# One matmul for the second norm, two own transposes, the bias sum on GpSimd, and a new order of the first loads and of the last image's norm

## The chip, the cores and the metric

The kernel runs on 8 cores of one Trainium2 chip. Every core runs the same program. The metric is the device time of the slowest core, in microseconds (us). Engines are called as in the profile: PE (TensorE), DVE (VectorE), ACT (ScalarE), POOL (GpSimd), SP (the queue that issues DMAs).

## What is computed

The input is 32 images of 32x32 positions with 192 channels. With `gn` a group norm over 32 groups of 6 channels, the reference is:

```python
x = x + moe(gn(x))       # softmax router, 2 of 4 experts, gelu, fc1 192 -> 4 x 48, fc2 4 x 48 -> 192
x = x + spiking(gn(x))   # two linear layers (192 -> 768 -> 192), each followed by a leaky unit:
# v = v + (x_t - v) / 2;  s = (v >= 1);  v = v * (1 - s);  the output is s, and t is the image
```

The scan of the leaky units runs over all 32 images in order, for every position and channel on its own.

## The kernel before

An image has 1024 tokens, 8 tiles of 128. The norms need sums over a whole image, so every core computes the expert layer for all 32 images and all 8 tiles. The spiking layers are split: each core does them for its own tile only (tile 0, since the host rolls the tiles core by core), for all 32 images in order.

The program is five lists of instructions written out by hand, one per engine, joined by semaphores. The outer loop runs over iterations i, the inner one over 9 slots. In iteration i the engines do fc1 of image i (slots 0 to 3, two tiles each, `fc1`, L334 and L336), the transposes and fc2 of image i-1 (slots 4 to 8, `transposes` L360 and L361, `fc2` L374 and L375), the residual sum of image i-1 on DVE (`residual`, L787), the statistics of image i+2 for the first norm (`channel_stats` L631, `group_norm1` L348, `read_groups1` L652, `mean_square1` L657, `minus_variance1` L661, `bounded_variance1` L666), and the second norm of image i-2: `group_norm2` (L385) sums over the partitions with a matrix of ones, DVE picks the groups (`pick_groups2` L684, `means2` L692), POOL takes the root (`inverse_root2` L938), ACT normalizes the own tile (`normalize_own` L550). `own_transposes` (L394 to L396) turns the own tile around; ACT copies it out (`keep_own` L541).

The spiking layers are done in groups q of two images, the last two groups of one image each. Tables give the slot of each step: `high` (ACT, L559) and `low` (DVE, L711, L712) split the tile in two float parts, `lif1` (PE, L420), `potential_inputs` (ACT, L572), `chain` (DVE, L796, L804, L805), `lif2` (PE, L436), `second` (DVE: `second_carry` L813, `second_potentials` L819, `second_spikes` L824, L827). `LAST_PLACES` holds the slots of the last three groups, and `gn2_slots` those of the second norm.

POOL does, per iteration and in this order, `inverse_root2`, `mix` (L954, eight products of gelu and expert weight), `sums_of_tiles` (L965 twice, L968: halves of the sums that DVE finishes with L678) and `inverse_root1` (L930, L932). In iterations 1 and 2 it also makes the low parts of the weights (L945 to L948). ACT makes the high parts in slot 8 of iterations 0 to 2 (`weights_high`, L488 to L496).

Waits that matter below: `fc2(t, p)` for odd p waits on `gn1_read`, since the result of `group_norm1` lies in the same bank; `sums_of_values` (L678) waits on POOL's halves; `warm_up` (L443) is a run of 12 matmuls whose result nobody reads.

## Time and profile before

| | us |
|---|---|
| median of 3 runs | 577.54 (577.17 to 578.09) |
| the profiled execution | 579.19 |
| its span on the slowest core, core 5 | 577.4 |
| spans of the 8 cores | 571.1 to 577.4 |
| PE busy | 558.7 (97%) |
| DVE busy | 521.2 (90%) |
| ACT busy | 367.8 (64%) |
| POOL busy | 313.6 (54%) |

A matmul in 32-bit floats shows as two records of PE (two passes), a transpose as one. Records of PE overlap, since each is shown up to its modelled end; the distance from one start to the next is what one costs in a row of them. The chain of waits shows those distances.

### The profile page before, as it was taken

Reading aid. Unit: us, or ns where it says so; the run is one execution under the profiler, and the core shown is the slowest. Engines: PE = TensorE matmul, PEld = TensorE weight load, DVE = VectorE, ACT = ScalarE, POOL = GpSimd, SP = SyncE. Lnnn points to the kernel's source line nnn. Section 1 sums busy time; section 2 is a strip of 40 time slices with the busy share of each in tenths; the row PEclk is TensorE's granted clock in tenths of the full one; section 3 lists DMA queues with packets and bytes.
Section 4 is the critical chain, followed back from the end, with each engine's and each line's share of the span. In section 5 each row is a group of like instructions: output and inputs, shape, how many; then the busy total and the mean of one; then the engine's idle time right before and its main releaser. Section 6 shows DMA issues by size and latency. Waiting matters only on the chain.

```text
span 577.4 us, 12304 instructions; the slowest of 8 cores (571.1 to 577.4 us)
## 1 busy us (share of the span) xinstructions
PE 558.7 (97%) x3838; PEld 546.5 (95%) x3838; DVE 521.2 (90%) x1703; ACT 367.8 (64%) x927; POOL 313.6 (54%) x492
## 2 busy tenths in 40 slices
PE   6889999999999999999999999999999999999995
PEld 6779999999999999999999999999999999999895
DVE  5648899999999999999999999999999999979776
ACT  2456775777767576776757667775757777675641
POOL 1327746675555567655556766555566655555620
PEclk8779999999999999999999999999999999999998
DMA  8933334423234343313434331333434132121000
GB/s 219 211 86 111 110 110 111 124 64 83 90 110 124 111 124 87 98 51 111 124 110 124 108 105 36 103 118 109 124 110 125 58 80 98 55 69 62 9 8 20
DMA packets 15740, 56.18 MB, mean 97 GB/s; under 512 B 2743, under 2 KB 8252, under 8 KB 12604
## 3 DMA queue, kind: packets, MB, share of 16 engines
q1 hardware_dynamic: 15676, 55.40, 33.9%
q8 instruction: 31, 0.51, 0.4%
q14 instruction: 33, 0.27, 0.2%
HBM read 52.25 MB, written 3.15 MB: 96 GB/s over the span
## 4 chain that ended last, share of the span: by engine, by line
PE 86%; DVE 4%; SPq 3%; DMA 2%; issue 2%; POOL 1%; ACT 1%; POOLq 0%; DVEq 0%
PE f_ps L374 15%; PE f_ps L375 14%; PE f_ps L334 13%; PE f_ps L336 13%; PE lif_ps L420 9%; PE lif_ps L436 7%; PE t_ps L360 4%; PE t_ps L361 4%; SPq L305 2%; DMA xT<-x_cols 2%; PE misc_ps L385 2%; PE f_ps L420 2%; POOL mixed L954 1%; DVE bn L631 1%; PE misc_ps L394 1%
## 5 line engine op out<-in xcount | busy, mean ns | idle before, releaser
L954 POOL TENSOR_TENSOR mixed<-gelu,mixed 128x192 f32<-128x192 f32 x256 | 138.2, 572 | 27.1 <-DVE mixed L774 27.0
L334 PE MATMUL f_ps<-fc_w,xT 96*128 96x196 f32 x512 | 130.5, 336 | 3.9 <-ACT xT L511 2.2
L374 PE MATMUL f_ps<-fc_main,hT_main 128*128 128x192 f32 x512 | 130.0, 335 | 0.6 <-ACT hT_tail L522 0.3
L336 PE MATMUL f_ps<-fc_w,xT 97*128 97x196 f32 x512 | 129.2, 333 | 0.0
L375 PE MATMUL f_ps<-fc_tail,hT_tail 68*128 68x192 f32 x512 | 125.9, 327 | 0.0
L938 POOL TENSOR_TENSOR rstd<-var,minus_half 128x2 f32<-128x2 f32 x32 | 22.4, 701 | 187.4 <-DVE var L705 187.4
L334 PEld LDWEIGHTS f_ps<-fc_w,xT 96*128 96x128 f32 x512 | 90.9, 193 | 5.5 <-ACT gelu L506 2.8
L336 PEld LDWEIGHTS f_ps<-fc_w,xT 97*128 97x128 f32 x512 | 93.1, 193 | 0.0
L375 PEld LDWEIGHTS f_ps<-fc_tail,hT_tail 68*128 68x128 f32 x512 | 91.0, 191 | 0.0
L631 DVE BATCH_NORM_STATS2 bn<-xT 96x6 f32<-96x512 f32 x128 | 79.9, 676 | 11.0 <-DMA xT<-x_cols 11.0
L374 PEld LDWEIGHTS f_ps<-fc_main,hT_main 128*128 128x128 f32 x512 | 84.3, 191 | 4.1 <-issue 3.3
L511 ACT ACTIVATE xT<-xT,shift,rstd 96x1024 f32<-96x1024 f32 x64 | 79.5, 1244 | 9.5 <-POOL shift L932 9.5
L787 DVE TENSOR_TENSOR x<-f_ps,xs 128x384 f32<-128x384 f32 x128 | 70.3, 550 | 16.4 <-PE f_ps L375 16.3
L965 POOL TENSOR_TENSOR halves<-x 128x384 f32<-128x384 f32 x64 | 76.8, 1218 | 4.4 <-DVE x L787 4.4
L530 ACT ACTIVATE squares<-x 128x768 f32<-128x768 f32 x64 | 54.2, 847 | 28.3 <-DVE x L787 28.2
L505 ACT ACTIVATE logits<-f_ps 128x8 f32<-128x8 f32 x128 | 22.3, 174 | 76.9 <-PE f_ps L336 76.9
L506 ACT ACTIVATE gelu<-f_ps 128x384 f32<-128x384 f32 x128 | 62.2, 487 | 0.0
L360 PE MATMUL t_ps<-ident,mixed 128*128 128x128 f32 x256 | 61.5, 273 | 0.0
L361 PE MATMUL t_ps<-ident,mixed 128*68 128x128 f32 x256 | 61.3, 273 | 0.0
L673 DVE TENSOR_REDUCE sums<-squares 128x32 f32<-128x768 f32 x64 | 59.1, 944 | 0.5
L521 ACT ACTIVATE hT_main<-t_ps 128x256 f32<-128x256 f32 x128 | 48.8, 382 | 12.3 <-PE t_ps L361 12.1
L436 PE MATMUL lif_ps<-w_parts,spikes 128*128 128x192 f32 x384 | 51.6, 284 | 3.0 <-DVE spikes L805 3.0
(103 smaller groups left out, 1131.6 us busy)
## 6 DMA issues: line engine op xcount, KB each, us to landing
xT<-x_cols SPq DMA_DIRECT2D x32, 768.0 KB, 7.4
xs<-x_rows SPq DMA_DIRECT2D x32, 768.0 KB, 4.8
out<-result SPq DMA_DIRECT2D x32, 96.0 KB, 4.3
w_raw<-w_t SPq DMA_DIRECT2D x1, 576.0 KB
u<-w_t SPq DMA_DIRECT2D x1, 384.0 KB
u<-w_t SPq DMA_DIRECT2D x2, 192.0 KB
fc_w<-fc_cat SPq DMA_DIRECT2D x2, 73.5 KB
fc_main<-fc_rows SPq DMA_DIRECT2D x1, 96.0 KB
```

Of the source, the lines that this page charges most:

```text
L334: nc.tensor.matmul(f1_out[p % 2][:, a, :], cols[0:CUT, 0, tile], fc1_w[0:CUT, 0, :], start=True, stop=False)
L336: last = nc.tensor.matmul(f1_out[p % 2][:, a, :], cols[:, 1, tile], fc1_w[:, 1, :], start=False, stop=True)
L360: nc.tensor.transpose(bank[:, P * a:P * a + P], tile[:, 0:P], ident[:])
L361: last = nc.tensor.transpose(bank[0:TAIL + E, 2 * P + P * a:2 * P + P * a + P], tile[:, P:CE], ident[:])
L374: nc.tensor.matmul(f2_out[p % 2][:, a, :], hT_main[:, tile], fc2_main[:], start=True, stop=False)
L375: last = nc.tensor.matmul(f2_out[p % 2][:, a, :], hT_tail[:, tile], fc2_tail[:], start=False, stop=True)
L436: last = nc.tensor.matmul(lif_ps[:, 0:C], spikes[:, m, n, :], w2_parts[:, m, part, :], start=m == 0 and part == 0, stop=m == M - 1 and par ...
L511: last = nc.scalar.activation(place, place, ACT.Identity, bias=shift1[:, g:g + 1], scale=rstd1[:, g:g + 1])
L631: last = nc.vector.bn_stats(bn1[:, g, h, :], cols[0:CUT, g, half])
L787: nc.vector.tensor_tensor(x1[:, tiles, :], f2_out[p % 2], xs[t % ROW_RING][:, tiles, :], ALU.add)\
L954: last = nc.gpsimd.tensor_tensor(mixed[i % 2][:, j, 0:C].rearrange("p (e u) -> p e u", e=E), gelu[i % 2][:, j, :].rearrange("p (e u) -> p ...
L965: nc.gpsimd.tensor_tensor(halves[:, 2 * h:2 * h + 2, :], x1[:, PAIRS * h:PAIRS * h + 2, :], x1[:, PAIRS * h + 2:PAIRS * h + 4, :], ALU.add)
```

## The change

On PE, `group_norm2` becomes one matmul with 128 columns in place of two with 64 that were summed, and `own_transposes` does two transposes, not three. DVE then picks and adds twice as many elements in `pick_groups2` and `means2`. The second half of the turned tile now holds channels 64 to 191 as they are; `low` writes its difference to partitions 0 to 63 from partitions 64 to 127, and the host's mask follows.

`second_carry` goes from DVE to POOL, as a plain sum of state and bias that `second_potentials` halves. The three steps of the first norm behind the copy stand in slots 6 and 7, read the matmul's result where it lies, and `gn1_read` is signalled by the third of them and no longer by the copy.

At the start: the columns of image 0 come in two loads and are normalized in two halves; rows of ones are set by POOL, not DVE; the loads of image 3's columns and image 1's rows stand ahead of the spiking weights; PE waits for the fc2 weights alone; six matmuls of `warm_up` follow fc1 of image 0; the weights' high parts are made in iterations 1 and 2, their low parts in 2 and 3. At the end, the second norm of image 31 and `high` of the last group come earlier, `low` of the last but one and the two remaining chains of group 14 later.

```diff
 LAST_PLACES = (
-    dict(high=(-1, 7), low=(-1, 8), lif1=((0, 4), (0, 5), (0, 6)), chain=(((0, 6), (1, 1)), ((0, 7), (1, 1))),
+    dict(high=(-1, 7), low=(-1, 8), lif1=((0, 4), (0, 5), (0, 6)), chain=(((0, 6), (1, 2)), ((0, 7), (1, 2))),
...
-    dict(high=(0, 7), low=(0, 8), lif1=((1, 1), (1, 1)), chain=(((1, 5),), ((1, 5),)), lif2=((1, 6),), second=((1, 6),)),
-    dict(high=(1, 3), low=(1, 3), lif1=((1, 5), (1, 5)), chain=(((1, 7),), ((1, 7),)), lif2=((1, 8),), second=((1, 8),)),
+    dict(high=(0, 7), low=(1, 0), lif1=((1, 1), (1, 1)), chain=(((1, 5),), ((1, 5),)), lif2=((1, 6),), second=((1, 6),)),
+    dict(high=(1, 1), low=(1, 3), lif1=((1, 5), (1, 5)), chain=(((1, 7),), ((1, 7),)), lif2=((1, 8),), second=((1, 8),)),
...
-    return (4, 4, 7) if i < images else (5, 5, 7) if i == images else (0, 2, 3)
+    return (4, 4, 7) if i < images else (5, 5, 7) if i == images else (0, 1, 1)
...
-                (ident[:], identity), (gmask[:], group_mask),
             ):
                 sp.dma_start(dst, src).then_inc(first_in, 16)
             load_cols(1)
             load_cols(2)
+            for dst, src in (
+                (ident[:], identity), (gmask[:], group_mask),
+                (fc2_main[:], fc2_rows[0:P]), (fc2_tail[0:TAIL], fc2_rows[P:C]), (fc2_tail[TAIL:TAIL + E], fc2_b),
+            ):
+                sp.dma_start(dst, src).then_inc(fc2_in, 16)
             load_rows(0)
+            load_cols(3)
+            load_rows(1)
...
             def group_norm2(t):
...
-                for h in range(2):
-                    last = nc.tensor.matmul(misc_ps[:, 0:2 * GROUPS], ones[:],
-                                            sums2[:, h, :, :].rearrange("p k g -> p (k g)"), start=h == 0, stop=h == 1)
-                last.then_inc(gn2_done, 1)
+                nc.tensor.matmul(misc_ps[:, 0:4 * GROUPS], ones[:], sums2[:].rearrange("p h k g -> p (h k g)"),
+                                 start=True, stop=True).then_inc(gn2_done, 1)
...
             def own_transposes(t):
...
-                nc.tensor.transpose(misc_ps[:, P:2 * P], x1[:, 0, C - P:C], ident[:])
-                nc.tensor.transpose(misc_ps[0:TAIL, P:2 * P], x1[:, 0, P:C], ident[:]).then_inc(x1T_written, 1)
+                nc.tensor.transpose(misc_ps[:, P:2 * P], x1[:, 0, C - P:C], ident[:]).then_inc(x1T_written, 1)
...
+                    if (i, slot) == (0, 3):
+                        warm_up(WARM_UP // 2, lif_ps)
...
+            def normalize_first():
+                act.wait_ge(rstd1_ready, 1)
+                for h in range(2):
+                    for g in range(2):
+                        place = xT[0][0:CUT, g, S // 2 * h:S // 2 * h + S // 2]
+                        last = nc.scalar.activation(place, place, ACT.Identity, bias=shift1[:, g:g + 1],
+                                                    scale=rstd1[:, g:g + 1])
+                    last.then_inc(first_xhat if h == 0 else xhat_ready, 1)
...
-                    if slot == 8 and 0 <= i < 3:
-                        weights_high(i)
+                    if (i, slot) == (1, 8):
+                        weights_high(0)
+                    if (i, slot) == (2, 8):
+                        weights_high(1)
+                        weights_high(2)
...
-                nc.vector.tensor_copy(gstat1[:], gn1_out.rearrange("p (g k) -> p g k", g=2))\
-                    .then_inc(gn1_read, 1)
...
+                means = gn1_out.rearrange("p (g k) -> p g k", g=2)[:, :, 0]
+                land("gmean1", nc.vector.tensor_copy(gmean1[:], means))
...
+                land("square1", nc.vector.tensor_tensor(square1[:], means, gmean1[:], ALU.mult))
...
+                nc.vector.scalar_tensor_tensor(var1[:], gn1_out.rearrange("p (g k) -> p g k", g=2)[:, :, 1], -GN_EPS,
+                                               square1[:], ALU.add, ALU.add).then_inc(gn1_read, 1)
...
-                land("carry2", nc.vector.scalar_tensor_tensor(carry2[:], v2[:], 0.5, half_b2[:], ALU.mult, ALU.add))
...
+                nc.vector.scalar_tensor_tensor(u2[:], carry2[:], 0.5, lif_ps[:, 0:C], ALU.mult, ALU.add)\
+                    .then_inc(y_read, 1)
...
+                nc.gpsimd.tensor_tensor(carry2[:], v2[:], b2_rows[:], ALU.add).then_inc(carry2_ready, 1)
...
+                second_carries(i, range(0, 4))
                 if 0 <= i - 2 < T:
                     inverse_root2(i - 2)
                 if 0 <= i < T:
                     mix(i)
+                second_carries(i, range(4, SLOTS))
                 if 0 <= i - 1 < T:
                     sums_of_tiles(i - 1)
...
-    mask[C:] = mask[P:C]
+    mask[P:] = mask[C - P:C].copy()
```

Three places in the order of instructions. The first is SP's queue at the start of the program, before and then after; `xT<-x_cols` are columns of an image, `xs<-x_rows` its rows, `u<-w_t` and `w_raw` the spiking weights, `half_b` and `b_rows` the biases.

```order
L277 DMA xT<-x_cols 96x2048 x2
L284 DMA xs<-x_rows 128x1536
L305 DMA fc_main<-fc_rows 128x192
L305 DMA fc_tail<-fc_rows 64x192
L305 DMA fc_tail<-fc_b 4x192
L305 DMA u<-w_t 128x768
L305 DMA u<-w_t 64x768 x2
L305 DMA w_raw<-w_t 128x6x192
L305 DMA half_b<-b 128x6x1
L305 DMA half_b<-b 128x192
L284 DMA xs<-x_rows 128x1536
L277 DMA xT<-x_cols 96x2048 x2
```

```order
L307 DMA fc_tail<-fc_b 4x192
L290 DMA xs<-x_rows 128x1536
L283 DMA xT<-x_cols 96x2048
L290 DMA xs<-x_rows 128x1536
L317 DMA u<-w_t 128x768
L317 DMA u<-w_t 64x768 x2
L317 DMA w_raw<-w_t 128x6x192
L317 DMA half_b<-b 128x6x1
L317 DMA b_rows<-b 128x192
L283 DMA xT<-x_cols 96x2048
```

The columns of image 3 moved from behind the two bias loads to ahead of the spiking weights; those of image 4 stayed behind.

The second place is DVE in slots 5 to 8 of an odd iteration in the middle of the program, before and after; `x<-f_ps,xs` is `residual`, `gstat`, `gmean`, `square` and `var` are the first norm's, `carry`, `u`, `v` and `result` are `second`'s.

```order
L787 TENSOR_TENSOR x<-f_ps,xs 128x384
L774 TENSOR_TENSOR mixed<-top,denom 128x8x4
L813 SCALAR_TENSOR_TENSOR carry<-v,half_b 128x192
L787 TENSOR_TENSOR x<-f_ps,xs 128x384
L819 TENSOR_TENSOR u<-lif_ps,carry 128x192
L652 COPY gstat<-f_ps 96x4
L824 SCALAR_TENSOR_TENSOR v<-u 128x192
L827 SCALAR_TENSOR_TENSOR result<-u,own_x 128x192
L787 TENSOR_TENSOR x<-f_ps,xs 128x384
L657 TENSOR_TENSOR square<-gstat 96x2
L661 SCALAR_TENSOR_TENSOR var<-gstat,square 96x2
L787 TENSOR_TENSOR x<-f_ps,xs 128x384
```

```order
L820 TENSOR_TENSOR x<-f_ps,xs 128x384
L807 TENSOR_TENSOR mixed<-top,denom 128x8x4
L820 TENSOR_TENSOR x<-f_ps,xs 128x384
L844 SCALAR_TENSOR_TENSOR u<-carry,lif_ps 128x192
L683 COPY gmean<-f_ps 96x2
L688 TENSOR_TENSOR square<-f_ps,gmean 96x2
L692 SCALAR_TENSOR_TENSOR var<-f_ps,square 96x2
L850 SCALAR_TENSOR_TENSOR v<-u 128x192
L853 SCALAR_TENSOR_TENSOR result<-u,own_x 128x192
L820 TENSOR_TENSOR x<-f_ps,xs 128x384
L697 TENSOR_SCALAR var<-var 96x2
L820 TENSOR_TENSOR x<-f_ps,xs 128x384
```

The carry is gone from between the first two residual sums, and the product and the sum of the first norm moved ahead of the third.

The third place is DVE at the end, from the last residual sum (image 31), before and after; `x1n_lo` and `x1n` are `low`.

```order
L787 TENSOR_TENSOR x<-f_ps,xs 128x384
L711 TENSOR_TENSOR x1n_lo<-x1T,x1n 128x128
L712 TENSOR_TENSOR x1n<-x1T,x1n 64x128
L673 TENSOR_REDUCE sums<-squares 128x32
L813 SCALAR_TENSOR_TENSOR carry<-v,half_b 128x192
L673 TENSOR_REDUCE sums<-squares 128x32
L678 TENSOR_REDUCE sums<-halves 128x32
L819 TENSOR_TENSOR u<-lif_ps,carry 128x192
L824 SCALAR_TENSOR_TENSOR v<-u 128x192
L827 SCALAR_TENSOR_TENSOR result<-u,own_x 128x192
L796 SCALAR_TENSOR_TENSOR u<-v,u 128x3x128 x2
```

```order
L820 TENSOR_TENSOR x<-f_ps,xs 128x384
L704 TENSOR_REDUCE sums<-squares 128x32 x2
L709 TENSOR_REDUCE sums<-halves 128x32
L844 SCALAR_TENSOR_TENSOR u<-carry,lif_ps 128x192
L744 TENSOR_TENSOR x1n_lo<-x1T,x1n 128x128
L745 TENSOR_TENSOR x1n<-x1T,x1n 64x128
L850 SCALAR_TENSOR_TENSOR v<-u 128x192
L853 SCALAR_TENSOR_TENSOR result<-u,own_x 128x192
L715 TENSOR_TENSOR picked<-misc_ps,gmask 128x256
L724 TENSOR_REDUCE stat<-picked 128x4
```

The sums of image 31 moved ahead of `low`, and the picks of its norm ahead of the two chains.

## Rows read from the trace of the kernel before

**Rows 1.** Spans and mean granted TensorE clock of two cores.

```profile
core 2: 571.3 us, clock 0.985
core 5: 577.4 us, clock 0.981
```

**Rows 2.** Stretches of core 5: length, busy time by engine, PEclk, DMA share, GB/s.

```profile
26.00:33.00 7.00, 6.50 (x20) 5.98 (x21) 1.25 (x4) 2.95 (x9) 3.71 (x9) 0.50 0.98 245
120.00:140.00 20.00, 20.00 (x141) 19.63 (x140) 19.30 (x64) 13.14 (x33) 12.68 (x20) 1.00 0.29 80
```

**Rows 3.** DVE alone, in one period of two images.

```profile
98.80:132.00 33.20, 32.09 (x107) 1.00 0.38 107
```

**Rows 4.** Chain of waits, pieces by start and length: second norm, own transposes, warm-up.

```profile
52.83 0.39 PE misc_ps L385 x4
58.40 0.11 PE misc_ps L394
561.46 2.70 PE t_ps L443 x24
```

**Rows 5.** Timelines of SP and DVE, start: start, length, operation, idle before it.

```profile
10.07 9.91 SPq L305 DMA_DIRECT2D half_b<-b  x2
21.55 2.19 SPq L277 DMA_DIRECT2D xT<-x_cols  x2
34.73 2.47 DVE L631 BATCH_NORM_STATS2 bn<-xT 96x6 f32<-96x512 f32 x4 [7.22 <-DMA xT<-x_cols]
```

**Rows 6.** PE's timeline, second half of fc1 of image 2: cores 2 and 5.

```profile
41.83 0.60 PE L334 MATMUL f_ps<-fc_w,xT 96*128 96x196 f32 x2 [0.77 <-ACT gelu L506]
49.02 0.60 PE L334 MATMUL f_ps<-fc_w,xT 96*128 96x196 f32 x2 [0.77 <-ACT gelu L506]
```

**Rows 7.** ACT's timeline on core 5: the high part of the second weights, iteration 2.

```profile
61.42 1.15 ACT L496 ACTIVATE w_parts<-w_raw 128x1152 fp32r<-128x1152 f32 x1
```

**Rows 8.** DVE by line, from 132 us on: nanoseconds min/median/max.

```profile
L684 DVE TENSOR_TENSOR picked<-misc_ps,gmask x24: 275/282/285, 135.0 to 515.7; 128x128 f32<-128x128 f32 x24
L692 DVE TENSOR_REDUCE stat<-picked x24: 220/226/231, 135.4 to 516.1; 128x4 f32<-128x128 f32 x24
L813 DVE SCALAR_TENSOR_TENSOR carry<-v,half_b x24: 338/348/386, 137.3 to 528.4; 128x192 f32<-128x192 f32 x24
L657 DVE TENSOR_TENSOR square<-gstat x23: 451/453/456, 139.8 to 505.3; 96x2 f32<-96x2 f32 x23
L661 DVE SCALAR_TENSOR_TENSOR var<-gstat,square x23: 428/430/433, 140.3 to 505.8; 96x2 f32<-96x2 f32 x23
L787 DVE TENSOR_TENSOR x<-f_ps,xs x96: 532/546/559, 136.8 to 524.1; 128x384 f32<-128x384 f32 x96
```

**Rows 9.** DVE's timeline: the same product while POOL stands, and the longest sum.

```profile
10.07 0.16 DVE L657 TENSOR_TENSOR square<-gstat 96x2 f32<-96x2 f32 x1
44.78 0.92 DVE L661 SCALAR_TENSOR_TENSOR var<-gstat,square 96x2 f32<-96x2 f32 x1
```

**Rows 10.** Timelines of POOL, DVE and PE around slot 6 of an odd iteration.

```profile
141.64 2.33 POOL L965 TENSOR_TENSOR halves<-x 128x384 f32<-128x384 f32 x2
145.15 0.55 DVE L678 TENSOR_REDUCE sums<-halves 128x32 f32<-128x384 f32 x1 [0.20 <-POOL halves L968]
149.19 0.56 PE L385 MATMUL misc_ps<-sums,ones 128*128 128x64 f32 x4
138.33 0.15 DVE L652 COPY gstat<-f_ps 96x4 f32<-96x4 f32 x1
139.17 0.49 PE L374 MATMUL f_ps<-fc_main,hT_main 128*128 128x192 f32 x2
```

**Rows 11.** Chain of waits at the end of the program.

```profile
551.66 0.45 DVE x L787
...
556.73 3.35 PE f_ps L420 x30
560.09 1.37 PE lif_ps L436 x12
```

More of the change, by code:

```diff
@@ L218, in spiking_moe_kernel @@
         first_in = sem("first_in")
+        fc2_in = sem("fc2_in")
+        first_cols = sem("first_cols")
+        first_xhat = sem("first_xhat")
         second_in = sem("second_in")
@@ L325, in fc1 @@
             def fc1(i, p):
-                if p == 0:
+                if i == 0 and p == 0:
+                    pe.wait_ge(first_xhat, 1)
+                elif p == 0 or (i, p) == (0, 2):
                     pe.wait_ge(xhat_ready, i + 1)
@@ L428, in lif2 @@
                     pe.wait_ge(u1_ready, units_before[q + 1])
+                if q == 0 and n == 0:
+                    pe.wait_ge(weights_lo, 2)
                 if lif2_before[q] + n >= 1:
@@ L438, in lif2, with warm_up @@
                 last.then_inc(lif2_done, 1)
-            def warm_up(count):
+            def warm_up(count, bank=t_ps[1]):
                 for _ in range(count):
-                    nc.tensor.matmul(t_ps[1][:, 0:P], ones[:], ones[:], start=True, stop=True)
+                    nc.tensor.matmul(bank[:, 0:P], ones[:], ones[:], start=True, stop=True)
             pe.wait_ge(ones_set, 1)
@@ L591, in _ @@
                         out_of_psum(t, slot - 3)
-                    earlier = 2 if i == 0 else 0
-                    if slot in (4 - earlier, 5 - earlier) and 0 <= i + 1 < T:
+                    earlier = 3 if i == 0 else 0
+                    if (i, slot) == (-1, 4):
+                        normalize_first()
+                    if slot in (4 - earlier, 5 - earlier) and 1 <= i + 1 < T:
                         normalize(i + 1, slot + earlier - 4)
@@ L626, in channel_stats @@
             def channel_stats(i, g):
[L627 removed]
+                if (i, g) == (0, 0):
+                    dve.wait_ge(first_cols, 16)
+                else:
+                    dve.wait_ge(cols_loaded[i % COL_RING], 16 * (i // COL_RING + 1))
                 cols = xT[i % COL_RING]
@@ L691, in means2 @@
                 dve.wait_ge(rstd2_ready, t)
-                land("stat2", nc.vector.tensor_reduce(stat2[:], picked2[:], AX.X, ALU.add))
+                land("stat2", nc.vector.tensor_reduce(stat2[:], picked2[:].rearrange("p m h k g -> p m k h g"),
+                                                       AX.XY, ALU.add))
             def mean_square2():
@@ L823, in second_spikes @@
                 dve.wait_ge(y_read, t + 1)
-                land("v2", nc.vector.scalar_tensor_tensor(v2[:], u2[:], 1.0, u2[:], ALU.is_lt, ALU.mult))
+                nc.vector.scalar_tensor_tensor(v2[:], u2[:], 1.0, u2[:], ALU.is_lt, ALU.mult).then_inc(v2_ready, 1)
                 dve.wait_ge(own_kept, t + 1)
@@ L830, in _ @@
             nc.vector.memset(ones[:], 1.0).then_inc(ones_set, 1)
-            for r in range(COL_RING):
-                last = nc.vector.memset(xT[r][CUT:CUT + 1, 1, :], 1.0)
-            last.then_inc(ones_set, 1)
             for i in range(-2, ITERATIONS):
@@ L843, in _ @@
                     chains = plan["chain"].get((i, slot), [])
-                    for piece in seconds:
-                        second_carry(*piece)
                     for piece in chains:
@@ L898, in _ @@
                             read_groups1(i + 2)
+                            mean_square1()
+                            minus_variance1()
                         elif slot == 7:
-                            mean_square1(i + 2)
-                    if norm:
-                        if slot == 7:
-                            minus_variance1()
-                        elif slot == 8:
-                            bounded_variance1()
+                            bounded_variance1(i + 2)
                     for q in plan["low"].get((i, slot), []):
@@ L924, in _ @@
             fence()
+            for r in range(COL_RING):
+                last = nc.gpsimd.memset(xT[r][CUT:CUT + 1, 1, :], 1.0)
+            last.then_inc(rows_set, 1)
+            fence()
             def inverse_root1(i):
@@ L969, in sums_of_tiles, with second_carry, second_carries @@
                     .then_inc(halves_ready, 1)
+            def second_carry(t):
+                if t == 0:
+                    pool.wait_ge(second_in, 16 * SECOND_LOADS)
+                else:
+                    pool.wait_ge(v2_ready, t)
+                nc.gpsimd.tensor_tensor(carry2[:], v2[:], b2_rows[:], ALU.add).then_inc(carry2_ready, 1)
+            def second_carries(i, slots):
+                for slot in slots:
+                    for q, n in plan["second"].get((i, slot), []):
+                        if groups[q][0] + n + 1 < T:
+                            second_carry(groups[q][0] + n + 1)
             for i in range(-2, ITERATIONS):
+                if i == 4:
+                    second_carry(0)
+                second_carries(i, range(0, 4))
                 if 0 <= i - 2 < T:
```

68 lines of the change are left out of this document (31 added, 37 removed).

## The prediction

> **What bounds the kernel now.** I read the stretches of the whole program first. In the middle PE is busy without a gap (20.00 of 20.00 us) at full clock, while DVE has 19.30, ACT 13.14 and POOL 12.68 [rows 2]. Two images take 33.20 us there, and DVE is busy for 32.09 of them [rows 3]: PE sets the pace, and DVE stands 1.1 us per pair behind being the bound. So an instruction taken from PE there is worth its distance to the next, and whatever DVE gains or loses is worth nothing until that 1.1 us is used up.
>
> At the start the cores differ: core 5 spans 577.4 us, core 2 571.3 [rows 1]. The difference is there by iteration 2: the second half of fc1 of image 2 begins at 49.02 us on core 5 and at 41.83 on core 2 [rows 6]. On core 5 DVE had stood 7.22 us for the columns of image 3, whose load was issued at 21.55, behind two bias loads that held SP for 9.91 us [rows 5]. The metric is the slowest core, so this wait is on the path. The end is a chain: lif1 of group 15, lif2, a warm-up, lif1 of group 16, and so on [rows 4, 11].
>
> **The middle.** Two 64-column matmuls of the second norm are four records in 0.39 us. The new one has the shape of a warm-up matmul (128 columns against ones), of which 12 took 2.70, so 0.225. That saves 0.165 per image. A transpose of the own tile is 0.11 [rows 4]; one is gone. Together 0.275 us per image. I count 31 images: the first own transposes and the last norm lie in the start and the end. 31 x 0.275 = 8.5, less 0.3 for what falls in front of waits on ACT in iterations 2 and 3: **-8.2 us**. Bounds of the matmul: 0.34 (the x4 price with no gain from fewer passes, then -5 in all) and 0.195 (two of the four old records, then -9.2); I take 0.225, since that row has the very shape.
>
> DVE must keep up with pairs of 32.65 us. The carry goes (0.348 at the median, about 0.27 from start to start, twice per pair: -0.54). The picks double from 128 to 256 elements and the sum reads 256 for 128; they took 0.282 and 0.226 [rows 8], and I add 0.13 to each, in line with 384 elements in 0.546 [rows 8]: +0.52 per pair. The square and the sum of the first norm take 0.453 and 0.430, always [rows 8], but 0.16 when POOL stood still [rows 9]; the residual sum, with one input in PSUM, never varies by more than 0.03 [rows 8]. The new forms have one input in PSUM too, so I take 0.16 each: -1.1 per pair. If they stay held it is 0. DVE then has 31.0 to 32.1 of 32.65.
>
> POOL takes the carry. Half of a 384-element sum (2.33 for two) gives 0.58 [rows 10]. The one of slot 6 stands between `mix` and `sums_of_tiles`, and behind it wait the halves, DVE's last sum, which already waited 0.20 [rows 10], and then PE's norm. That wait grows to 0.8. With it DVE needs 31.6 to 32.7 of 32.65. PE's norm begins at 149.19, and the sum at 145.15 took 0.55 [rows 10]: 3.5 us to spare, so PE doesn't see it. I cost the move at nothing; the cover is DVE's slack.
>
> The Trainium skill (SBUF — State Buffer, Who interferes with whom) says that a DVE instruction with two inputs in SBUF contends with a GpSimd instruction that reads SBUF, under an exclusive lock, and one with at most one SBUF input doesn't. The rows agree (0.453 against 0.16, and the steady residual). It speaks for the PSUM forms, and against the carry on GpSimd, which can block DVE's chains of two SBUF inputs for its whole length; by it DVE would lose up to 1.16 per pair again.
>
> **The start.** On core 5 the columns of image 3 are now issued before 8 us. By the tensors' sizes 5.7 MB were queued ahead of their 0.77, and the lot had landed by 34.7 [rows 5]: 6.4 MB at 186 GB/s. Now 3.5 MB stand ahead, so they land near 23; DVE asks for them at 34.73 - 7.22 = 27.5. The 7.2 us wait goes, and core 5 should run like core 2: 49.02 to 41.8, **-7.2**. What is late next is the first image: its halves let fc1 start 1.4 us earlier, but image 1's columns still gate the rest, 0.5 us earlier than before: **-0.5**. Then I give back three things. The granted clock was 0.50, the lower level of 1.2 GHz, from 26 to 33 us [rows 2], hidden on core 5 by the DMA wait; PE had stood 2 us before, and the new order has a gap of about 2 us behind the first two tiles, though six matmuls fill the next. With the spread between cores: +1.4 (bounds 0 and 4). ACT's parts of the weights in iteration 1 gain a small bias (+0.2), and iteration 2 does two steps of 1.15 where it did one [rows 7], behind which fc1's banks wait: +1.15. The load of the spiking weights now ends near 34 us on core 5, where ACT asks at 38: hidden, with 4 us to spare. Sum: **-4.9** (bounds -8 and -1).
>
> **The end.** Before: lif1 of group 15 at 556.73, lif2 at 560.09, warm-up of 2.70, lif1 of group 16 behind it [rows 4, 11]. After, lif1 15 can start 0.5 earlier, because `low` no longer holds up the sums. But lif2 of image 29 now waits for chains that stand behind the norm's picks. I follow DVE from the last residual at 551.66 [rows 11]: two sums of 0.95, the second behind ACT's squares, to 554.0; the sum behind POOL's halves to 555.0; `second` and `low`, 1.5, to 556.5; picks 0.41, sum 0.42 and three small steps of 0.2 to 558.0; four chain steps on 384 elements of 0.48 and two of 0.34 to 560.6. So lif2 ends at 561.4; it ended at 561.46. The split of image 31 is ready at 561.2, 2.5 us sooner than before, but the same warm-up of 2.70 stands in PE's list. So lif1 16 starts at 564.1 as before: **0** (bounds -0.6 and +0.5). The end's reordering turns a wait into idle warm-up and brings nothing.
>
> **Sum.** -8.2 - 4.9 + 0 = -13.1. Of the profiled run: span 577.4 to 564.3, time 579.19 to 566.1. Of the median, 577.54 - 13.1 = **564.4 us**.
>
> **Rivals.**
> *DVE becomes the bound, or its late signal does.* `gn1_read` now comes from the third step. In an odd iteration the copy began at 138.33 and fc2 with p=3 at 139.17 [rows 10], now 139.06. Unheld, the three steps end at 138.9, 0.16 us in time. Held as before (0.45, 0.43) they end at 139.46: PE stands 0.4 per pair, and DVE at 32.7 is level with PE. 14.5 pairs x 0.4 = 5.8: 570.2 us. For it: the margin is thin. Against: PSUM inputs were never held. 0.12.
> *The start pays little.* The first gap drops the clock, or the weights land late and ACT holds gelu: +4, so 568.5. For it: the clock at 0.50 and the four microseconds to spare. 0.12.
> *The warm-up at the end and the start both give more.* Start at its bound, end -0.6: 560.7. 0.07.
> *Slower than before.* The same signal, with each of the two steps held for h us: it comes at 138.33 + 0.25 + 2h, and PE stands 2h - 0.48 in each odd iteration. Over 14.5 pairs this eats 13.1 us from h = 0.69 on. A sum of 0.92 was seen once [rows 9]; at that price it is 1.36 x 14.5 = 19.7, and the time 584.1 us. Against: two medians with hardly a spread, both under 0.46. 0.03.
> *It doesn't do what it says*: PE's instructions are surely fewer, but if PE's modelled ends hide another limit the middle stays at 16.6 us an image: 572.6. 0.04.
>
> **How the numbers follow.** The forecast has 0.62: 564.4, its own range 561.5 to 567.5. The other cases add 0.38. The range of 8 in 10 takes in the better start and most of the first two rivals: 560.0 to 571.0. A measurement can't tell less than 0.2% (1.2 us) from no change. Faster 0.95; within 0.2% 0.01, the far edge of the last rival with a poor start; slower 0.04.
>
> **What would show it.** The period of two images at 32.65 us in place of 33.20, with PE at 20.00 of 20.00; the norm's matmul as two records with about 0.22 between starts; DVE's square and sum of the first norm near 0.16; no wait of DVE for the columns of image 3, and fc1 of image 2 in its second half near 42 to 43 us on every core; spans within 3 us of each other; the warm-up at the end still on the chain. The forecast is wrong if PE waits for DVE in the middle, if the cores still differ by 6 us, or if the clock stays at half past 33 us.

## The result, and the profile after

| | before | after |
|---|---|---|
| time, median of 5 runs each | 577.17 | 583.94 |
| the profiled execution | 579.19 | 582.71 |
| its span on the slowest core | 577.4 (core 5) | 580.9 (core 7) |

The ratio of the times is 1.0099 (95% interval 1.0068 to 1.0129): the change makes the kernel slower by about 1%, 5.7 us. The forecast was 564.4 us, with a range that ended at 571. One of the five runs after was disturbed (606.6; the median of the other four is 583.3), as were single runs of some kernels below, and these are in no comparison. The profiled execution of before is 2.0 us above the median of its runs and that of after 1.2 below, so the spans differ by less (3.5) than the times.

**Spans and clocks of cores 5 and 7, after.** They answer to [rows 1].

```profile
core 5: 577.3 us, clock 0.994
core 7: 580.9 us, clock 0.983
```

**Where the time went.** One event of each image cuts a core's span into parts: DVE's product that makes the routing weights (`mixed<-top`). These are DVE's rows of images 4 and 30, of core 5 before and then of core 7 after (the slowest core of each; start, length, operation).

```profile
86.69 0.18 DVE L774 TENSOR_TENSOR mixed<-top,denom 128x32 f32<-128x32 f32 x1
518.59 0.18 DVE L774 TENSOR_TENSOR mixed<-top,denom 128x32 f32<-128x32 f32 x1
```

```profile
80.95 0.18 DVE L807 TENSOR_TENSOR mixed<-top,denom 128x32 f32<-128x32 f32 x1
520.08 0.18 DVE L807 TENSOR_TENSOR mixed<-top,denom 128x32 f32<-128x32 f32 x1
```

| slowest core | up to image 4 | 26 images | the rest | span |
|---|---|---|---|---|
| before | 86.7 | 431.9 (33.22 per two) | 58.8 | 577.4 |
| after | 81.0 | 439.1 (33.78 per two) | 60.8 | 580.9 |
| difference | -5.7 | +7.2 | +2.0 | +3.5 |
| forecast | -4.9 | -7.2 (26 x 0.275) | 0 | |

The start gave about what was forecast. The whole miss is in the middle, where 14.4 us lie between forecast and profile, and a little in the end. All eight cores have the same 439.1 to 439.2 in the middle, so it is no matter of one core or of its clock.

**The middle.** DVE's waits before and after, 100 to 500 us on core 5 (engine, line, what it waited for: us in total, times, the longest). Before:

```profile
DVE x L787 <- PE f_ps L375: 6.5, 12, 0.6
DVE sums L678 <- POOL halves L968: 2.6, 13, 0.2
PEld f_ps L374 <- issue: 3.0, 12, 0.4
```

After:

```profile
DVE sums L709 <- POOL halves L990: 28.0, 24, 1.2
PEld f_ps L361 <- DVE stat L674: 10.1, 12, 1.0
PE f_ps L361 <- DVE stat L674: 6.9, 12, 0.7
PE f_ps L387 <- DVE x L820: 4.0, 11, 0.4
```

Before, DVE waited for PE, and by 0.2 us for POOL. Now DVE waits 1.2 us for POOL in every iteration, and PE waits for DVE. The two busy shares say little of that. In one period of two images (length, then busy time of PE, PEld, DVE, ACT, POOL), where the line before had DVE at 32.09 [rows 3], DVE is less busy than it was, 31.20, and PE stands 0.92 of 33.80:

```profile
155.74:189.54 33.80, 32.88 (x228) 32.11 (x227) 31.20 (x104) 22.44 (x58) 20.76 (x33) 1.00 0.35 101
```

The period is a closed loop of two engines, DVE and POOL. DVE makes the routing weights; POOL's `mix` needs them; POOL's halves and their sum stand behind `mix` in POOL's queue; DVE's last sum (`sums<-halves`) needs that sum; and the next routing weights stand behind the last sum in DVE's queue. So a period has four legs, seen in DVE's rows of after on core 5:

```profile
155.74 0.55 DVE L709 TENSOR_REDUCE sums<-halves 128x32 f32<-128x384 f32 x1 [1.16 <-POOL halves L990]
164.18 0.18 DVE L807 TENSOR_TENSOR mixed<-top,denom 128x32 f32<-128x32 f32 x1
172.47 0.55 DVE L709 TENSOR_REDUCE sums<-halves 128x32 f32<-128x384 f32 x1 [1.18 <-POOL halves L990]
180.44 0.18 DVE L807 TENSOR_TENSOR mixed<-top,denom 128x32 f32<-128x32 f32 x1
189.54 0.55 DVE L709 TENSOR_REDUCE sums<-halves 128x32 f32<-128x384 f32 x1 [1.16 <-POOL halves L990]
```

The differences of the starts are 8.44, 8.29, 7.97 and 9.10. The same rows of before, from 145.15 [rows 10] on, begin with the third of these legs:

```profile
153.06 0.18 DVE L774 TENSOR_TENSOR mixed<-top,denom 128x32 f32<-128x32 f32 x1
161.84 0.55 DVE L678 TENSOR_REDUCE sums<-halves 128x32 f32<-128x384 f32 x1
170.41 0.18 DVE L774 TENSOR_TENSOR mixed<-top,denom 128x32 f32<-128x32 f32 x1
178.36 0.55 DVE L678 TENSOR_REDUCE sums<-halves 128x32 f32<-128x384 f32 x1 [0.21 <-POOL halves L968]
```

That is 7.91, 8.78, 8.57 and 7.95; in the order of the legs above, 8.57, 7.95, 7.91 and 8.78. I call the legs R1 and R2 (routing: from the last sum to the weights; in the changed kernel DVE alone works them off, without a wait) and M1 and M2 (mix: from the weights to the last sum; POOL sets them, and DVE waits at their end). POOL's rows in M1 and M2 after:

```profile
164.44 3.99 POOL L976 TENSOR_TENSOR mixed<-gelu,mixed 128x192 f32<-128x192 f32 x8
168.38 0.78 POOL L999 TENSOR_TENSOR carry<-v,b_rows 128x192 f32<-128x192 f32 x1
169.12 2.18 POOL L987 TENSOR_TENSOR halves<-x 128x384 f32<-128x384 f32 x2
171.44 1.00 POOL L990 TENSOR_TENSOR halves<-halves 128x384 f32<-128x384 f32 x1
...
180.70 5.27 POOL L976 TENSOR_TENSOR mixed<-gelu,mixed 128x192 f32<-128x192 f32 x8 [0.65 <-DVE mixed L807]
185.94 2.44 POOL L987 TENSOR_TENSOR halves<-x 128x384 f32<-128x384 f32 x2
188.52 0.99 POOL L990 TENSOR_TENSOR halves<-halves 128x384 f32<-128x384 f32 x1
```

Four parts of the change act on the loop. The picks and their sum took 0.28 and 0.23 and take more now, by their line over 24 images (nanoseconds min/median/max):

```profile
L715 DVE TENSOR_TENSOR picked<-misc_ps,gmask x24: 410/412/419, 109.7 to 499.8; 128x256 f32<-128x256 f32 x24
L724 DVE TENSOR_REDUCE stat<-picked x23: 354/357/364, 110.3 to 482.2; 128x4 f32<-128x256 f32 x23
L688 DVE TENSOR_TENSOR square<-f_ps,gmean x23: 155/156/157, 114.1 to 486.0; 96x2 f32<-96x2 f32 x23
L692 DVE SCALAR_TENSOR_TENSOR var<-f_ps,square x23: 155/156/158, 114.2 to 486.2; 96x2 f32<-96x2 f32 x23
```

That is +0.13 each, as forecast, but both stand in R1 and in R2, where DVE sets the length: +0.26 in R1, and +0.06 in R2, where DVE had waited 0.2 for ACT's tanh (its next step began 4.90 behind the last sum, 4.70 where nothing held it). The first norm's square and sum went from 0.45 and 0.43 to 0.16 and 0.16, again as forecast, but they stand in M1 and M2, where DVE waits for POOL anyway; M2 even grew by 0.32, and e8 below shows that this is their doing. The carry left DVE in R1 (-0.39) and came to POOL in M1, 0.78 in the queue and +0.34 in the leg; most of the difference is that POOL's `mix` and first halves there are shorter than before (3.99 and 2.18 for 4.14 and 2.40). By these the period grows by 0.26 + 0.06 + 0.32 - 0.39 + 0.34 = 0.59, from 33.21 to 33.80. What DVE gained was mostly in the legs that POOL sets; what it lost was in those that it sets itself.

### The profile page after: what moved, and what is told of

It is laid out like the page before. It is cut to its first block, busy times and chain, and to the rows that moved or that the text cites. A ratio compares the mean times of both kernels' runs of the same rounds, so it can differ in the third digit from the quotient of the medians.

```text
span 580.9 us, 12140 instructions; the slowest of 8 cores (577.0 to 580.9 us)
## 1 busy us (share of the span) xinstructions
PE 551.8 (95%) x3754; PEld 537.8 (93%) x3754; DVE 504.5 (87%) x1667; ACT 366.5 (63%) x928; POOL 337.9 (58%) x528
## 4 chain that ended last, share of the span: by engine, by line
POOL 34%; issue 23%; DVE 17%; PE 15%; POOLq 8%; ACT 2%; DVEq 0%
POOL mixed L976 19%; POOLq L936 8%; POOL halves L987 7%; DVE bn L661 4%; POOL halves L990 4%; PE f_ps L387 3%; PE f_ps L388 3%; PE f_ps L347 2%; PE f_ps L349 2%; DVE x L820 2%; PE lif_ps L448 1%; POOL carry L999 1%; DVE u L829 1%; DVE spikes L838 1%; PE lif_ps L430 1%
## 5 line engine op out<-in xcount | busy, mean ns | idle before, releaser
L976 POOL TENSOR_TENSOR mixed<-gelu,mixed 128x192 f32<-128x192 f32 x256 | 144.4, 597 | 19.1 <-DVE mixed L807 19.1
L347 PE MATMUL f_ps<-fc_w,xT 96*128 96x196 f32 x512 | 128.9, 332 | 3.4 <-ACT gelu L519 3.4
L349 PE MATMUL f_ps<-fc_w,xT 97*128 97x196 f32 x512 | 127.9, 331 | 0.0
L524 ACT ACTIVATE xT<-xT,shift,rstd 96x1024 f32<-96x1024 f32 x62 | 76.9, 1241 | 0.0
L987 POOL TENSOR_TENSOR halves<-x 128x384 f32<-128x384 f32 x64 | 72.3, 1148 | 3.9 <-DVE x L820 3.9
L704 DVE TENSOR_REDUCE sums<-squares 128x32 f32<-128x768 f32 x64 | 59.1, 943 | 0.6
```

The source lines that it names most:

```text
L347: nc.tensor.matmul(f1_out[p % 2][:, a, :], cols[0:CUT, 0, tile], fc1_w[0:CUT, 0, :], start=True, stop=False)
L349: last = nc.tensor.matmul(f1_out[p % 2][:, a, :], cols[:, 1, tile], fc1_w[:, 1, :], start=False, stop=True)
L524: last = nc.scalar.activation(place, place, ACT.Identity, bias=shift1[:, g:g + 1], scale=rstd1[:, g:g + 1])
L976: last = nc.gpsimd.tensor_tensor(mixed[i % 2][:, j, 0:C].rearrange("p (e u) -> p e u", e=E), gelu[i % 2][:, j, :].rearrange("p (e u) -> p ...
L987: nc.gpsimd.tensor_tensor(halves[:, 2 * h:2 * h + 2, :], x1[:, PAIRS * h:PAIRS * h + 2, :], x1[:, PAIRS * h + 2:PAIRS * h + 4, :], ALU.add)
```

## The experiments

The times are medians, with the ratio to runs of the kernel before on the same chip. The legs are in us, from the starts of the same DVE rows on core 5, one period each.

| kernel | time | ratio, 95% | R1 | M1 | R2 | M2 | per two images |
|---|---|---|---|---|---|---|---|
| before | 577.2 | 1 | 8.57 | 7.95 | 7.91 | 8.78 | 33.22 |
| after | 583.9 | 1.0099 (1.0068 to 1.0129) | 8.44 | 8.29 | 7.97 | 9.10 | 33.78 |
| e1, carry on DVE | 582.5 | 1.0075 (1.0057 to 1.0092) | 8.83 | 7.99 | 7.97 | 9.11 | 33.93 |
| e2, carry later on POOL | 577.3 | 0.9981 (0.9964 to 0.9998) | 8.44 | 7.72 | 8.15 | 9.11 | 33.44 |
| e3, before + carry on POOL | 578.9 | 1.0018 (0.9990 to 1.0046) | 8.18 | 8.35 | 7.70 | 8.82, 9.15 | 33.03 |
| e4, before + PE's savings | 583.5 | 1.0104 (1.0072 to 1.0136) | 8.84 | 8.02 | 7.97 | 8.77 | 33.63 |
| e5, after + statistics ahead | 564.0 | 0.9767 (0.9741 to 0.9793) | 7.37 | 8.28 | 7.56 | 9.12 | 32.35 |
| e6, before + statistics ahead | 577.5 | 0.9990 (0.9968 to 1.0011) | 7.48 | 8.85 | 6.99 | 9.87 | 33.20 |
| e7, e2 + weights first | 570.1 | 0.9857 (0.9831 to 0.9882) | 7.99 | 8.18 | 7.89 | 8.84 | 32.91 |
| e8, after + old first norm | 579.7 | 1.0030 (1.0018 to 1.0043) | 8.44 | 8.35 | 7.97 | 8.77 | 33.51 |

The last column is the mean of 13 periods on core 5 (images 4 to 30).

**e1 and e2: the carry.** e1 puts it back on DVE, e2 leaves it on POOL but later in the queue.

```diff
 # e1, DVE; POOL's second_carry and its calls are gone
+                land("carry2", nc.vector.tensor_tensor(carry2[:], v2[:], b2_rows[:], ALU.add))
```

```diff
 # e2, POOL's loop
                     mix(i)
-                second_carries(i, range(4, SLOTS))
                 if 0 <= i - 1 < T:
                     sums_of_tiles(i - 1)
                 if i + 2 < T:
                     inverse_root1(i + 2)
+                second_carries(i, range(4, SLOTS))
```

> The changed kernel with one part undone: the bias sum of the second neuron (carry) is on DVE again. Theory A: the middle is set by a closed loop DVE routing weights, POOL mix, POOL carry in odd iterations, POOL halves, DVE's last sum, DVE routing. The carry stands in it with 0.75 us per two images (33.80 now), so the period falls to about 33.05 and the time by 14.5 x 0.75 = 11, to 573. DVE's wait for the POOL halves nearly goes. Rival B: the carry's place is innocent; the period is long because PE waits for DVE's late signals (first norm) or because DVE and POOL hold each other up. Then the time stays at 582 to 584.

> The changed kernel with the carries of slots 4 to 8 moved in POOL's list from behind the mix to behind the halves and the first norm's root; they stay on POOL, so POOL and DVE have the same instructions. Theory A: only the place counts, so the gain is that of the carry on DVE: period 33.05 us, 573 us. Theory C: it is POOL's amount of work or its contention with DVE that costs, not the place: no gain, 582 to 584.

e2 went as theory A has it in the leg (M1 from 8.29 to 7.72) and gained 6.6 us, 4 less than expected: M1 gave 0.57 where 0.75 was expected, and R2 grew by 0.18, as DVE waits for ACT's tanh there again. Of the 6.6 us the middle gives 4.3 (434.9 for 439.1 on the slowest core), the rest lies at both ends. With the same instructions on both engines, theory C falls as far as the amount of work goes. Nor is POOL held less in M1 of e2: its `mix` takes 3.99 us as in the changed kernel, and the two instructions of its first halves 1.18 and 1.19 where they took 1.19 and 1.01.

e1 missed: 582.5 where 573 was expected, the time that the rival B had, though by e2 the carry's place is not innocent. In the period shown M1 lost 0.30 (in others 0.49, with R2 0.19 longer), but the carry came back into R1 (+0.39): it goes from one engine's leg to the other's, and its move is worth nothing either way. DVE's rows of e1:

```profile
260.31 0.55 DVE L707 TENSOR_REDUCE sums<-halves 128x32 f32<-128x384 f32 x1 [1.17 <-POOL halves L996]
269.14 0.18 DVE L805 TENSOR_TENSOR mixed<-top,denom 128x32 f32<-128x32 f32 x1
277.13 0.55 DVE L707 TENSOR_REDUCE sums<-halves 128x32 f32<-128x384 f32 x1 [1.16 <-POOL halves L996]
```

So theory A, which looked at POOL's part alone, was half of the cause.

**e3 and e4: one part alone on the kernel before.** e3 moves the carry (code as in the changed kernel). e4 takes the norm's one matmul, the two own transposes and the picks of 256 elements:

```diff
-                for h in range(2):
-                    last = nc.tensor.matmul(misc_ps[:, 0:2 * GROUPS], ones[:], ...
+                nc.tensor.matmul(misc_ps[:, 0:4 * GROUPS], ones[:], sums2[:].rearrange("p h k g -> p (h k g)"), ...
```

> The kernel before with the carry alone moved to POOL, in the places of the changed kernel (the scaling of the second bias on ACT goes, and u is formed with the factor 0.5). Theory A: before, the loop through POOL was within 0.2 to 0.5 us of PE's pace of 33.20 per pair; 0.75 more in odd iterations makes it 33.4 to 33.75, so 3 to 8 us slower than before: 580 to 586. Rival (the cover that the prediction named, DVE's slack of 1.1 us per pair, holds): 577, no change.

> The kernel before with PE's savings alone: one matmul for the second norm, two own transposes, and DVE's doubled picks and their sum (256 for 128 elements). Theory A: PE's 0.55 us per pair are worth nothing, because the loop through POOL was within about 0.2 us of PE's pace, and the doubled picks lie on that loop with 0.13 x 2 per image: period 33.2 to 33.6, so 577 to 582 us. The prediction's step (PE sets the pace, DVE's slack covers the picks): period 32.65 to 32.8, 569 to 571 us.

e3: 578.9, not told apart from before. Its middle is even a little shorter on core 5 (33.03), as R1 and R2 lose 0.39 and 0.21 and M1 gains 0.40. Theory A's 580 to 586 was too high for the same reason as in e1.

e4: 583.5, beyond what theory A gave (577 to 582), and 13 us above what the prediction's step gave. R1 is 8.84 and R2 7.97, M1 and M2 nearly as before. PE's savings alone, which were the core of the forecast, make the kernel slower by 1%, since their price on DVE is paid on the loop (+0.27 in R1, +0.06 in R2). This part alone lengthens the 26 images by 5.3 us on the slowest core (437.2 for 431.9), three quarters of the changed kernel's 7.2. That its time is the changed kernel's too is chance: e4 is without the new start, and its last part is shorter (58.5 for 60.8).

Theory D came from these four: DVE counts in R1 and R2, POOL in M1 and M2, and PE's pace is a floor for the sum.

**e5 and e6: the loop shortened without any work taken away.** Where DVE waits 1.2 us for POOL, the first two statistics of the image after next can be made. The same lines were moved in both:

```diff
                         sums_of_squares(s, 1)
+                    if slot == 0 and norm:
+                        channel_stats(i + 2, 0)
+                    if slot == 0 and summed:
                         sums_of_values(s)
...
-                    if slot in (1, 2) and norm:
-                        channel_stats(i + 2, slot - 1)
+                    if slot == 2 and norm:
+                        channel_stats(i + 2, 1)
```

> The changed kernel with one thing moved on DVE: the first pair of statistics of the image after next (1.20 us, its length in the leg behind the last sum) stands ahead of the last sum instead of behind it, where DVE waits 1.17 us for POOL in each iteration. Theory D (two-engine loop: between the last sum and the routing weights DVE alone sets the length, 7.97 and 8.44 us; between the weights and the last sum POOL does, 9.11 and 8.28): the first two legs lose 1.20 each, the others stay within 0.2, so the loop needs about 31.5 us per pair and PE's 32.65 set the pace: 583.9 - 14.5 x 1.15 = 567 (566 to 570). Rival C (late signals to PE or contention of DVE and POOL make the period): the work on DVE and POOL is the same, 580 to 584.

> The kernel before with the same move of the statistics, otherwise untouched. Theory D: before, PE's pace of 33.2 us per pair and the loop through DVE and POOL stood side by side; with the loop shortened by over 1 us the period stays at PE's 33.2 (33.0 to 33.2): 575 to 577.5. If the loop alone had set the period before, it falls towards 32.2 and the time to 563 to 568.

Both went as theory D has it in the period: with the loop shortened it falls to PE's pace in the one and stays at it in the other. e5 is 3.3% (19 us) faster than the changed kernel. It lands at 564.0, below the expected 566 to 570, since PE's pace there is 32.35 and not 32.65; R1 lost 1.07 and R2 only 0.41, as DVE waits for ACT and PE now. The rows of its legs, and the same period by engine:

```profile
202.57 0.55 DVE L709 TENSOR_REDUCE sums<-halves 128x32 f32<-128x384 f32 x1
210.13 0.18 DVE L807 TENSOR_TENSOR mixed<-top,denom 128x32 f32<-128x32 f32 x1
219.25 0.55 DVE L709 TENSOR_REDUCE sums<-halves 128x32 f32<-128x384 f32 x1
226.62 0.18 DVE L807 TENSOR_TENSOR mixed<-top,denom 128x32 f32<-128x32 f32 x1
234.90 0.55 DVE L709 TENSOR_REDUCE sums<-halves 128x32 f32<-128x384 f32 x1
```

```profile
202.57:234.90 32.33, 32.33 (x228) 32.05 (x227) 31.40 (x105) 22.44 (x57) 20.74 (x33) 1.00 0.36 104
```

PE is busy for 32.33 of 32.33 us: now it does set the pace, and DVE, 0.2 us busier than in the changed kernel, does not. In e6 the period stays at 33.20, with the legs redistributed (6.99 and 7.48 against 9.87 and 8.85). So PE's pace of 33.20 was a real floor before, as the prediction read it. What it didn't see is that POOL's part of the loop ended with it to within 0.2 us: DVE waited 0.20 for POOL at the end of M1, and in M2 POOL's last halves (160.68, 1.13 long) ended 0.03 before DVE's last sum began at 161.84.

**e7: the weights ahead of a residual sum**, on top of e2.

```diff
+                    if slot == 5 and route:
+                        expert_weights(i)
                     if slot >= 5 and added:
                         residual(t, slot - 5)
...
-                    if slot == 5 and route:
-                        expert_weights(i)
                     if norm:
```

> The changed kernel with the carries of slots 4 to 8 behind the halves (period 33.42), and the routing weights ahead of the residual sum in slot 5. Theory D: the residual (0.46 us) leaves the DVE leg of the even iteration, where POOL had 0.65 us idle behind the second norm's root; in odd iterations POOL's root ends only when the weights are ready, so nothing is gained there. Period 33.42 - 0.46 = 32.96, time 577.3 - 6.7 = 570.6 (569 to 573). Rival C: no gain, 577.

570.1 against an expected 570.6, the period 32.91 against 32.96; the total came nearer than the legs. Between the legs it went otherwise than expected: not R2 alone but R1 too lost (8.44 to 7.99), M1 gave 0.46 back, since POOL's root of the second norm is not done when the weights are (`mix` begins 0.67 behind them, 0.26 in e2), and M2 was 0.27 shorter.

**e8: the first norm's steps as before.**

> The changed kernel with the first norm's steps as before (copy to SBUF that gives the signal, square and sum from SBUF in slot 7, bound in slot 8). Theory D: the new steps save DVE 0.56 us per image, but in the legs in which POOL sets the length, so the saving is worth nothing: 583 to 585. Rival: the new steps' later signal holds PE back, then undoing them gains 3 us or more; or their saving counts, then undoing them costs 4 us or more (588).

579.7, faster than the changed kernel by 0.7%. "Worth nothing" was wrong: the faster steps cost 4 us. By its size this fits the rival, a late signal to PE. But in the changed kernel PE has no wait that this signal ends (its waits above are for `stat` and `x`), and the leg that changed is M2 alone (9.10 to 8.77). The reason is in POOL's halves there, 2.44 us after and 1.96 in e8. After, DVE's and POOL's rows in M2 (POOL's first halves are the first 1.0 of the x2 row above):

```profile
186.90 1.48 POOL L987 TENSOR_TENSOR halves<-x 128x384 f32<-128x384 f32 x1
```

```profile
186.98 0.54 DVE L829 SCALAR_TENSOR_TENSOR u<-v,u 128x384 f32<-128x384 f32 x1
```

And in e8:

```profile
220.42 0.99 POOL L989 TENSOR_TENSOR halves<-x 128x384 f32<-128x384 f32 x1
221.56 1.14 POOL L992 TENSOR_TENSOR halves<-halves 128x384 f32<-128x384 f32 x1
```

```profile
221.26 0.57 DVE L828 SCALAR_TENSOR_TENSOR u<-v,u 128x384 f32<-128x384 f32 x1
```

DVE's `u` reads two tensors in SBUF. With slower steps ahead it starts at 221.26 and meets POOL at the turn of two instructions, and the second takes 1.14 where it took 0.99. With the faster steps it falls into the second instruction of POOL's halves, which takes 1.48 in place of 0.99. The Trainium skill (SBUF — State Buffer, Who interferes with whom) says that a DVE instruction with two inputs in SBUF and a GpSimd instruction that reads SBUF get in each other's way, and that the order of issue decides who is held. The traces agree with the first: POOL was held for 0.49 us beside an instruction of 0.54. The second they don't bear out by the order of the starts (which are rough on POOL): POOL's halves began at 186.90, 0.08 before DVE's `u`, and yet it was POOL that was held. The prediction had looked at this rule in one direction only, POOL holding DVE.

In all 13 legs M2 of the changed kernel on core 5 this instruction takes 1.47 to 1.48, in all of e8 0.99 to 1.00. It is the time at which `u` comes that decides, not the faster steps as such: e7 has these too, and there it takes 1.01 and M2 8.84. The kernel before has such long instructions too: in its M2 the first of the halves takes 1.59, and `mix` 4.68. In e4, e8 and the changed kernel `mix` takes 5.27 and that instruction 1.01, so the leg is no longer for it.

**e9: the start alone**, on the kernel before.

> The kernel before with the start of the changed kernel alone (order of the loads, first image in halves, ACT's weights later, memsets on POOL, six warm-ups); middle and end as before, but u is formed with the factor 0.5. The prediction's step gives -4.9 us (bounds -8 and -1). By the marks of the profiles the slowest core reached the routing weights of image 4 at 86.7 us before and at 81.0 after: -5.7. With PE's pace of 33.20 kept in the middle: 578.2 - 5.7 = 572.5 (571 to 574). The rival 'the start pays little': 576 to 577.5.

573.9, ratio 0.9926 (0.9897 to 0.9955), so -4.3 us (-6.0 to -2.6) beside before. The expected 572.5 was 1.4 too low, and the measured time lies at the upper end of its 571 to 574. Its middle is at 33.20 on every core, and its slowest core reaches the weights of image 4 at 80.8. The start pays, and by the marks it pays the same with either middle.

**e10 to e12: the end**, on top of e5. e11 has this edit, e10 the carry of e1, e12 both:

```diff
-                    if (i, slot) in ((T, 8), (T + 1, 2)):
+                    if (i, slot) == (T, 8):
                         warm_up(WARM_UP)
```

> The changed kernel with the first pair of statistics ahead of the last sum, and the carry on DVE. The middle runs at PE's pace there (32.35 us per pair, DVE busy 31.40): 0.55 us more on DVE makes 31.95, so the period stays within 32.35 to 32.6. Behind the weights of image 30 the carry on DVE took 57.1 to 58.4 us and the one on POOL 59.1 to 60.8, so the end gains up to 2 us: 562 (561 to 564.5). If the carry on POOL was worth something here, the period goes to 32.6 or more and the time to 566.

> The changed kernel with the statistics moved and without the 12 warm-up matmuls behind the last image but one (no work of the output is left out). The prediction said that these 2.70 us eat what the end's new order wins. Lif1 of the last image then starts where the second neuron's matmuls end, its input being ready by then; the last but one image's spikes come about 0.7 us late for the next step, so -2.0 (to -2.7): 562. Rival: PE's clock falls without them, and nothing or less is gained: 564 to 566.

> All three together: the changed kernel with the first pair of statistics ahead of the last sum, the carry on DVE, and without the last warm-up. If the gains at the end add up: 564.0 - 1.5 - 2.0 = 560.5 (559 to 562.5). If they share the same wait, the better of the two alone.

| kernel | time | ratio, 95% | up to image 4 | 26 images | rest |
|---|---|---|---|---|---|
| e5 | 564.0 | 0.9767 (0.9741 to 0.9793) | 83.1 | 420.5 | 60.7 |
| e10 | 568.2 | 0.9815 (0.9783 to 0.9848) | 81.9 | 426.7 | 57.8 |
| e11 | 561.7 | 0.9705 (0.9675 to 0.9734) | 81.3 | 420.5 | 56.9 |
| e12 | 565.5 | 0.9774 (0.9745 to 0.9803) | 80.9 | 426.5 | 56.1 |

(Parts of the slowest core of the profiled execution. The 60.7 of e5 and the 60.8 of the changed kernel hold 1.5 to 1.7 for the clock; cores without that have 59.1 in both, e10 57.2 to 58.4, e11 56.9, e12 55.1 to 56.1.) e10 missed: the carry on DVE gives back 0.8 to 1.9 us at the end, but costs 6.1 in the middle, 32.82 per two images, where up to 32.6 was expected. With the statistics moved, DVE waits only about 0.5 to 0.7 us per period in either kernel (7 periods of e10: 2.4 for gelu, 1.4 for ACT's `u`, 1.2 for PE), so the carry's 0.5 is paid. The intervals of e10 and e5 overlap a little, those of e12 and e11, which differ by the carry too, do not: there the carry on POOL is worth about 4 us. e12 missed as well, 565.5 where 560.5 was expected, since its middle has the same 6.0 of the carry; at the end both gains show, 55.1 to 56.1 for e11's 56.9.

e11 is the fastest: without the last warm-up the rest is 56.9 for 59.1, near the expected -2.0, and the whole is 3% faster than before and 4% faster than the changed kernel. The warm-up stood where the prediction had it: in the chain of waits of the changed kernel on core 7 it stands whole between the last but one image's second neuron and lif1, and in e11 (core 5) there is only a short wait for ACT there (pieces by start and length).

```profile
562.39 1.62 PE lif_ps L448 x12
564.01 2.70 PE t_ps L455 x24
566.71 3.30 PE f_ps L430 x30
```

```profile
542.41 1.45 PE lif_ps L448 x11
543.86 0.27 ACT u L594
544.12 0.14 issue
544.26 3.54 PE f_ps L430 x30
```

## Why the prediction was wrong, step by step

- **"PE sets the pace"** [rows 2, 3]: right, as e6 shows, but it was not the only thing that did. The step that failed is the next one: "DVE stands 1.1 us per pair behind being the bound", and "whatever DVE gains or loses is worth nothing until that 1.1 us is used up". DVE's idle time lay in three places, 0.55 before a residual in M2, 0.2 before the last sum at the end of M1, and 0.2 in R2; in R1 there was none. So 0.26 more in R1 could not be paid for from it, and POOL's work had no slack at all in M1 and M2. The sum over a period (31.0 to 32.1 of 32.65) was right, with 31.20 measured, and said nothing.
- **The middle**: -7.2 forecast for these 26 images, +7.2 measured. PE's price was under-read: with PE as the bound (e5) the saving is 0.85 us per two images, not 0.55. From start to start the norm went from 0.37 to 0.18 (the mean of an odd and an even iteration, where 0.225 was taken), the own transposes from 0.33 to 0.22, and two short stalls of PE, 0.16 and 0.23 per period by the distances of the starts (one is the wait for `issue` in the rows of before), are gone too: 0.37 + 0.22 + 0.39, less 0.1 that the matmul behind the norm takes longer. That e5's 564.0 is all but the forecast's 564.4 is chance: its slowest core gains 3.6 at the start, 11.4 in the middle and loses 1.9 at the end.
- **DVE's prices**: picks and sum +0.13 each, first norm 0.16 each: right to 0.01. Only their place decided, and the saving turned into a loss of 0.33 in M2 (e8).
- **"I cost the move at nothing"**: on the kernel before it is nothing (e3). On POOL in M1 it takes 0.78, not 0.58; by its place there it costs over 4 us (e2), about what it saves in R1 (e1); where DVE has little slack left it saves 4 (e12 beside e11). "That wait grows to 0.8" (1.17 measured) was seen, and dismissed, since PE's norm had 3.5 us to spare. Not PE's norm stands behind that wait but DVE's next routing.
- **The start**: -4.9 forecast, -4.3 by the ratio (e9), -5.7 by the marks. DVE's wait for the columns of image 3 fell from 7.22 to 0.64 on core 5, as forecast, but that the sum came out is in part luck. The second half of fc1 of image 2 began at 39.84 on core 5, 9.2 earlier than before and ahead of the forecast's 42 to 43, and the granted clock from 26 to 33 us was 1.00 on every core, so the first gap cost nothing. What was given back came later: PE stood 1.55 us for ACT's gelu up to 54.96, and on core 7 the clock fell behind that (below).
- **The end**: 0 forecast, +0.3 on core 5 (59.15 for 58.83) and +2.0 on core 7. The warm-up was where it was expected. The carry over POOL adds a step to a chain of single instructions there, 0.8 to 1.9 us by e10 and e12, and wasn't in the sum; what the reorder gives is not measured apart; some cores add a drop of the clock (below).
- **The rivals**: "DVE becomes the bound, or its late signal does" came nearest by place, with 570.2, and "slower than before" by its time of 584.1. Neither has the mechanism. No run shows the late signal: in the changed kernel's period PE stands twice, 0.55 for `stat` and 0.37 for `x`.

## What to carry to other kernels

Slack belongs to a stretch between two handovers, not to an engine. Follow one round of every loop through the queues (who waits for this, and what stands behind it there), write down its legs and who sets each, and price every edit in its leg: in this kernel work added to a leg without a wait cost in full (0.26 in R1), and work taken from a leg that another engine set gave nothing, or less than nothing. Two loops that end within 0.2 us of each other look like one bound in the busy times; and where an engine waits once in each round, work that is ready can be moved into the wait. Alone that gave nothing (e6), since PE's pace held; in the changed kernel, with the savings on PE, it gave 19 us (e5), and without it those savings gave less than nothing (e4).

## What the runs showed of the hardware that was not expected

Behind the same stand of PE the clock fell on one core and not on another. In the changed kernel cores 5 and 7 did the same work in these two stretches (the third number from the right is the granted clock); first core 5:

```profile
45.00:60.00 15.00, 13.36 (x87) 12.78 (x86) 10.92 (x43) 11.65 (x28) 11.96 (x17) 1.00 0.40 107
538.00:550.00 12.00, 10.12 (x76) 9.81 (x75) 10.27 (x19) 7.02 (x20) 5.17 (x6) 1.00 0.01 3
```

and core 7:

```profile
45.00:60.00 15.00, 13.45 (x76) 13.05 (x76) 9.71 (x31) 10.39 (x24) 11.94 (x17) 0.89 0.37 106
538.00:550.00 12.00, 10.11 (x63) 9.51 (x62) 7.92 (x15) 6.15 (x16) 5.84 (x9) 0.86 0.03 10
```

In the first stretch PE stood 1.55 us on either core, up to 54.96 on core 5 and 55.24 on core 7, and in the second 1.89 us, up to 540.38 and 542.27. The clock was still 1.00 up to each stand. Behind it it stayed so on core 5; on core 7 it was 0.50, the lower level of 1.2 GHz, from 56 to 58 us and from 544 to 546. Core 7 was 0.28 us behind core 5 at the first stand and 1.9 at the weights of image 4, so it lost 1.6, and 1.7 in the last part; as the slowest core sets the time, one such core in eight is enough. The other surprise is the direction of the hold between DVE and POOL: in M2 an instruction of 0.54 us on DVE made one of 0.99 on POOL last 1.48, so that a saving of 0.56 on DVE became a loss of 0.33 on the loop.
